# Attention keys and queries: the first heads' half prepared alone, the rest beside the first max products

## The chip, the cores and the metric

The kernel runs on one core of one Trainium2 chip. The metric is the device time of one execution in microseconds (us), the median of several runs. A core has TensorE (PE, matrix products), VectorE (DVE), ScalarE (ACT), GpSimd (POOL) and SyncE (SP), which here only issues DMAs and waits. Sixteen DMA engines move data between HBM, the core's SBUF and back.

## The reference

```python
x = x + attention(layernorm(x), ctx, ctx, tau, delta, Wq, bq, Wk, bk, Wv, bv, Wo, bo)
x = x + one_of_8_experts(layernorm(x))
x = x + windowed_attention(ctx, layernorm(x))
x = x + slot_ffn(layernorm(x))

# attention: x is (1, 2048, 256), ctx is (1, 1601, 256), 16 heads of 16
qh, kh, vh = ((a @ W.T + b).reshape(B, -1, 16, 16) for a, W, b in ...)
scores = einsum('blhe,bshe->bhls', qh, kh) * tau + delta[:, None, None, :]
a = softmax(scores / 4, axis=-1)
out = einsum('bhls,bshd->blhd', a, vh).reshape(B, L, D) @ Wo.T + bo
```

## The kernel before

**Layout of keys and queries.** Each fp32 key and query is cut into three bf16 parts (high, middle, low). A product of two such numbers is then a single bf16 matmul whose contraction holds six groups of 16 rows, one for each pair of parts that counts, three rows for delta and two for the row maximum. So `kst` (k_stack) holds for each of 16 heads 101 rows of 1601 keys, and `qst` (q_stack) for each group of 4 heads the matching rows of a chunk of 512 queries. Getting the parts from the projection's layout (256 features on 2 x 128 partitions) into six 16-row groups for each head moves data between partitions: it is done by DMA, by way of the DRAM tensors `k_parts` and `q_parts`.

**Stages.** (1) A preparation: layer norms of the four chunks of x (`L`), their transposes (`T`), key blocks of 512 columns (`K`, four, the last of 65 columns), query blocks (`Q`, four), 13 value tiles (`V`), condition scalars (`C`), delta's parts (`D`), masks and window products (`M`, `W`, `X`). (2) The *first max products*: the row maxima of the scores of the first 4-head group of chunk 0, in 64 units and 14 more of group 1 (`UNITS + LEAD` = 78): PE writes 128 x 401 scores into one of a ring of 3 banks, DVE reduces them. (3) Four chunks; each is 52 slots (`SLOTS`) of score product, exp and probability-value product, with the next group's max units and the previous chunk's FFN work spread among them by a table of due times (`JOBS`, `places`, `begin`, `go_on`). (4) The slot update and the output.

**The order of the preparation** is written out by hand in the list `START`, which PE, ACT and DVE each walk, doing their share of each step. A `K` or `Q` block has two halves of 128 features (m = 0, 1); each half is two accumulated fp32 products on PE (`project`), two activations on ACT (`block_hi`: the fp32 value, and its bf16 high part), and on DVE three operations (`split`: rest, middle part, low part). The halves of a block go to buffer `part_bufs[b % 2]` in the spaces of alphaT and attn_chunk; SP stores them to `k_parts` or `q_parts` (`store`), and the buffer is free when the store has landed (`wait_stored`). `gather_k` then brings the key columns to their places in `kst`: six DMAs for each block of columns, each of 16 partitions by 16 heads by 512 columns. After the last key block SP issues three DMAs of delta's rows, the last gather, 18 DMAs `load_q` for groups 0 to 2 of the queries, and only then the stores of later query blocks. The first unit waits for all of it:

```python
pe.wait_ge(s["ld_k"], 16 * (2 + 6 * len(k_cols)))
pe.wait_ge(s["ld_delta_k"], 48)
...
for v in range(UNITS + LEAD):
    ...
    max_unit(v % UNITS, 0, v // UNITS)
pe.wait_ge(s["blk_hi"], KT * N_BLOCKS)
pe.wait_ge(s["ld_fill"], N_FILL)
pe.wait_ge(s["ld_expert"], 32)
```

After the units PE waits for the expert weights, which SP may load only when all projections are done, since they overwrite `wqkv`; and each chunk's first score product waits for `m_loaded`, the two max rows that SP writes (`load_m`) after DVE's `max_out`.

Of the kernel before, what the change touches and what calls it, by code (L numbers as in the profile page):

```python
# [10 lines left out]
BF16 = mybir.dt.bfloat16  # L11
# [5 lines left out]
P = 128  # L17
# [7 lines left out]
HG = 4  # L25
# [20 lines left out]
PART_GROUPS = ((0, 0, 3), (3, 1, 2), (5, 2, 1))  # L46
DELTA_ROW = 96
# [7 lines left out]
START = ([("L", 0), ("C", 0), ("K", 0), ("T", 0), ("Q", 0), ("D", 0)] + [("V", i) for i in range(2)] + [("K", 1)]  # L55
         + [("V", i) for i in range(2, 4)] + [("K", 2)] + [("V", i) for i in range(4, 6)] + [("K", 3)]
         + [("V", i) for i in range(6, ST)] + [("L", 1), ("M", 0), ("T", 1), ("L", 2), ("Q", 1), ("T", 2), ("W", 0),
            ("L", 3), ("Q", 2), ("T", 3), ("X", 0), ("Q", 3)])
LAST_K = ("K", ST // 4)
BLOCKS = [step for step in START if step[0] in "KQ"]  # L60

# [99 lines left out]
def build(nc, io):  # L161
    with ExitStack() as ctx:
# [6 lines left out]
        def sem(name):  # L169
# [5 lines left out]
        k_parts = nc.dram_tensor("k_parts", (3, D, S), BF16, kind="Internal").ap()  # L175
# [26 lines left out]
        part_bufs = [raw[:, 0:3 * CT].bitcast(BF16).rearrange("p (m a t) -> p m a t", m=2, a=3)  # L202
                     for raw in (alphaT_raw, attc_flat)]
# [50 lines left out]
        rstd = sb("rstd", [P, TT])  # L254
        neg_half = sb("neg_half", [P, TT])
# [17 lines left out]
        def late(n_rows, *shape):  # L273
# [36 lines left out]
            blk_psum blk_hi blk_parts v_psum v_taken  # L310
            var_ready rstd_ready xn_ready xnT_psum xnT_ready
# [11 lines left out]
        parts_stored = [[sem(f"parts_stored{b}_{m}") for m in range(KT)] for b in range(2)]  # L323
# [75 lines left out]
        def _(sp):  # L399
# [21 lines left out]
            sp.wait_ge(s["consts_set"], 1)
            for r in (MAX_ROW, MAX_ROW + 1):
                sp.dma_start(kst[r:r + 1, :, :], ones_sb[0:H, 0:S]).then_inc(s["ld_k"], 16)
            for g in range(NG):
                sp.dma_start(qst[DELTA_ROW:DELTA_ROW + 3, g, :, :], ones_sb[0:3, :]).then_inc(s["ld_ones"], 16)

            def store(b, kind, i):

                at_col, n = k_cols[i] if kind == "K" else (CT * i, CT)
                dst = k_parts if kind == "K" else q_parts  # L430
                for m in range(KT):
                    sp.wait_ge(s["blk_parts"], KT * b + m + 1)
                    sp.dma_start(dst[:, P * m:P * m + P, at_col:at_col + n].rearrange("a p n -> p a n"),
                                 part_bufs[b % 2][:, m, :, 0:n]).then_inc(parts_stored[b % 2][m], 16)

            def gather_k(b, i):

                at_col, n = k_cols[i]
                for m in range(KT):
                    wait_stored(sp, b, m)  # L440
                for j, _, copies in PART_GROUPS:
                    for a in range(copies):
                        sp.dma_start(kst[16 * (j + a):16 * (j + a) + 16, :, at_col:at_col + n],  # L443
                                     k_parts[a, :, at_col:at_col + n].rearrange("(h e) s -> e h s", h=H))\
                          .then_inc(s["ld_k"], 16)

            for b, (kind, i) in enumerate(BLOCKS):
                store(b, kind, i)
                if b and BLOCKS[b - 1][0] == "K" and BLOCKS[b - 1] != LAST_K:
                    gather_k(b - 1, BLOCKS[b - 1][1])  # L450
                if BLOCKS[b] == LAST_K:
                    sp.wait_ge(s["delta_parts"], 1)
                    for a in range(3):
                        sp.dma_start(kst[DELTA_ROW + a:DELTA_ROW + a + 1, :, :], delta3[:, a, :]).then_inc(s["ld_delta_k"], 16)
                    gather_k(b, i)
                    sp.wait_ge(s["ld_delta_k"], 48)
                    for g in range(3):
                        load_q(sp, g, 0)

                    sp.dma_start(q_parts[:, :, T:T + CT], q_parts[:, :, 0:CT]).then_inc(s["q0_copied"], 16)  # L460
# [52 lines left out]
        def _(pool):  # L513
            pool.memset(neg_half[:], -0.5)
            pool.memset(eps[:], 1e-5)
            pool.memset(neg_big[:], -BIG)
            pool.memset(xn[:, :, D:D + 1], 1.0)
# [3 lines left out]
            def rsqrt(n):  # L521
# [6 lines left out]
            pool.drain()  # L528
            rsqrt(1)
            pool.memset(ones_sb, 1.0).then_inc(s["consts_set"], 1)  # L530
# [3 lines left out]

# [3 lines left out]
                .then_inc(s["ld_encwin"], 16)  # L538
            pool.drain()
# [25 lines left out]
        def _(act):  # L565
# [11 lines left out]
            def block_hi(b, kind, i):  # L577

                n = block_cols(kind, i)
                bias, scale = (qk_bias[:, 1, :], 1.0) if kind == "K" else (qk_bias[:, 0, :], tau[:, 2:3])  # L580
                for m in range(KT):
                    act.wait_ge(s["blk_psum"], KT * b + m + 1)
                    if b:
                        act.wait_ge(s["blk_parts"], KT * (b - 1) + m + 1)
                    act.activation(q32[:, m, 0:n], ps_e[m][:, 0:n], ACT.Identity, bias=bias[:, m:m + 1], scale=scale)
                    if b >= 2:
                        wait_stored(act, b - 2, m)
                    act.activation(part_bufs[b % 2][:, m, 0, 0:n], ps_e[m][:, 0:n], ACT.Identity,
                                   bias=bias[:, m:m + 1], scale=scale).then_inc(s["blk_hi"], 1)

            act.wait_ge(s["masks_ready"], 1)
            for kind, i in START:
                if kind in "KQ":
                    block_hi(BLOCKS.index((kind, i)), kind, i)
                if kind == "T":
                    act.wait_ge(s["xnT_psum"], i + 1)
                    act.copy(xnT[:], ps_m[:, 2:4, :]).then_inc(s["xnT_ready"], 1)  # L597
                if kind == "T" and i + 2 < NC:

                    act.dma_start((xa, xb)[i % 2][:], x_dram[:, TT * (i + 2):TT * (i + 3), :]).then_inc(x_start[i % 2], 16)  # L600
# [865 lines left out]
```

## Time and profile before

| | us |
|---|---|
| median of 3 runs (1205.41 to 1207.88) | 1205.46 |
| the profiled execution | 1201.54 |
| its span | 1199.9 |
| PE / DVE / ACT / POOL busy | 1021.9 / 809.4 / 562.3 / 44.1 |
| first reduce of the max units | 108.07 |
| first score product of chunk 0 | 145.75 |

Start times in the profile count from the start of the span. PE's busy time counts waiting matmuls, so it says little alone. "Issue" of a DMA is the time its queue spent on it; "landing" runs from the issue to the last byte. The chain of waits is followed back from the last instruction.

### The profile page before, as it was taken

The page shows a single profiled execution, that of the slowest core. Times are in us where ns is not written, and L with a number is a line of the kernel's source. Part 1 is how long each engine was busy: PE and PEld are TensorE (multiplying, and loading weights), DVE is VectorE, ACT ScalarE, POOL GpSimd, SP SyncE. Part 2 cuts the span into 40 slices and gives each one's busy share as a digit, 9 for nine tenths or more (in the row PEclk, how much of TensorE's full clock was granted, in tenths as well). Part 3 has the DMA queues.
Part 4 walks back from the last instruction along what each step waited for, and adds up shares of the span by engine and source line. Part 5 has one row for each costly group of instructions (what it writes and reads, how often), then busy time and mean ns, then how long its engine had stood idle before and what let it go on. Part 6 is the DMA issues. An engine that isn't in the chain of part 4 may idle for free.

```text
span 1199.9 us, 13638 instructions
## 1 busy us (share of the span) xinstructions
PE 1021.9 (85%) x4812; PEld 411.0 (34%) x4812; DVE 809.4 (67%) x1820; ACT 562.3 (47%) x1019; POOL 44.1 (4%) x54
## 2 busy tenths in 40 slices
PE   6446999999988998988899989888999898696656
PEld 3322233232333333433433334333333343243424
DVE  4446978787767777777677777776777677644232
ACT  4121066667644545666445556664455466301210
POOL 3110000000000000000000000000000000100000
PEclk9876599999989999999899999998999899978665
DMA  8996000000100000001000000010000000100512
GB/s 248 146 112 220 1 1 14 15 1 14 33 1 14 1 14 1 14 1 49 1 14 1 14 1 14 1 49 1 14 1 14 1 15 1 49 0 1 146 49 70
DMA packets 44238, 40.65 MB, mean 34 GB/s; under 512 B 10109, under 2 KB 42334, under 8 KB 43914
## 3 DMA queue, kind: packets, MB, share of 16 engines
q1 hardware_dynamic: 41594, 38.17, 13.6%
q10 hardware_dynamic: 2496, 1.35, 0.8%
q8 instruction: 38, 0.62, 0.2%
q0 software_dynamic: 80, 0.26, 0.2%
q14 instruction: 30, 0.25, 0.1%
HBM read 29.52 MB, written 10.59 MB: 33 GB/s over the span
## 4 chain that ended last, share of the span: by engine, by line
issue 46%; PE 26%; DVE 11%; DMA 6%; SPq 5%; ACT 2%; DVEq 2%; POOL 2%; POOLq 0%; ACTq 0%
DVE mx L1125 8%; PE ps_o L814 7%; PE ps_e L977 7%; PE ps_m L735 6%; DMA k_parts<-alphaT 2%; SPq L395 2%; DMA k_stack<-q_stack 2%; DMA xres<-in_x 1%; SPq L443 1%; PE ps_m L1040 1%; ACT probs L616 1%; PE ps_m L926 1%; SPq L419 1%; PE ps_m L929 1%; DMA x<-xres 1%
## 5 line engine op out<-in xcount | busy, mean ns | idle before, releaser
L1125 DVE TENSOR_REDUCE mx<-ps_m 128x1 f32<-128x401 f32 x1102 | 578.0, 568 | 203.7 <-PE ps_m L735 196.2
L616 ACT ACTIVATE probs<-ps_e 128x512 f32<-128x512 f32 (+1 forms) x832 | 472.6, 597 | 405.6 <-PE ps_e L977 404.8
L735 PE MATMUL ps_m<-k_stack,q_stack 99*128 99x401 bf16 x1102 | 356.7, 353 | 40.8 <-DVE mx L1125 40.0
L977 PE MATMUL ps_e<-q_stack,k_stack 101*128 101x512 bf16 (+1 forms) x832 | 326.2, 392 | 8.3 <-ACT probs L616 6.2
L814 PE MATMUL ps_o<-probs,v_heads 128*32 128x512 f32 (+1 forms) x1664 | 226.9, 618 | 0.0
L977 PEld LDWEIGHTS ps_e<-q_stack,k_stack 101*128 101x128 bf16 (+1 forms) x832 | 82.6, 99 | 302.1 <-ACT probs L616 207.5
L735 PEld LDWEIGHTS ps_m<-k_stack,q_stack 99*128 99x128 bf16 x1102 | 109.9, 100 | 175.9 <-DVE mx L1125 124.8
L880 PE MATMUL ps_m<-expert_w,xnT 128*128 128x512 f32 x256 | 130.8, 612 | 16.2 <-DVE xb L1254 16.2
L1254 DVE SCALAR_TENSOR_TENSOR xb<-ps_m,hot,xb 128x256 f32<-128x256 f32 x112 | 54.1, 483 | 18.3 <-PE ps_m L880 9.2
L880 PEld LDWEIGHTS ps_m<-expert_w,xnT 128*128 128x128 f32 x256 | 47.7, 196 | 48.3 <-DVE xb L1254 24.7
L814 PEld LDWEIGHTS ps_o<-probs,v_heads 128*32 128x32 f32 (+1 forms) x1664 | 33.0, 108 | 64.7 <-issue 56.1
L626 ACT COPY xnT<-ps_m 128x512 f32<-128x512 f32 x24 | 14.1, 586 | 48.7 <-PE ps_m L832 48.7
L832 PE MATMUL ps_m<-ident,xn 128*128 128x128 f32 x96 | 20.5, 321 | 17.4 <-DVE xn L1117 17.4
L524 POOL TENSOR_TENSOR var_e<-mv,eps 128x4 f32<-128x4 f32 x16 | 3.2, 199 | 698.3 <-DVE mv L1203 651.8
L763 PE MATMUL ps_m<-expert_w,probs 128*128 128x256 f32 (+1 forms) x52 | 13.8, 419 | 14.6 <-DVE v_heads L1087 14.6
L832 PEld LDWEIGHTS ps_m<-ident,xn 128*128 128x128 f32 x96 | 15.5, 170 | 23.4 <-DVE xn L1117 18.6
L723 PE MATMUL ps_e<-probs,expert_w 128*128 128x512 f32 (+1 forms) x32 | 14.5, 601 | 9.8 <-DMA probs<-in_ctxT 9.6
L552 POOL TENSOR_TENSOR xres<-xres,bo 128x1024 f32<-128x1024 f32 x4 | 9.4, 2355 | 357.6 <-DMA xres<-in_x 357.6
L926 PE MATMUL ps_m<-win_v,work 128*128 128x256 f32 x64 | 19.6, 400 | 1.9 <-ACT work L626 1.9
L842 PE MATMUL ps_m<-win_k,xnT 128*128 128x256 f32 x64 | 18.3, 422 | 2.1 <-issue 1.4
L929 PE MATMUL ps_m<-wc,xnT 128*128 128x256 f32 x64 | 19.1, 392 | 0.0
L723 PE MATMUL ps_e<-xnT,expert_w 128*128 128x512 f32 x32 | 16.3, 657 | 3.1 <-ACT xnT L597 3.1
(215 smaller groups left out, 617.3 us busy)
## 6 DMA issues: line engine op xcount, KB each, us to landing
q_stack<-q_parts SPq DMA_DIRECT2D x114, 64.0 KB, 2.2
k_stack<-k_parts SPq DMA_DIRECT2D x18, 256.0 KB, 14.0
q_parts<-attn_chunk SPq DMA_DIRECT2D x6, 384.0 KB, 5.8
expert_w<-in_expert_wT SPq DMA_DIRECT2D x2, 1024.0 KB, 6.0
xres<-in_x SPq DMA_DIRECT2D x4, 512.0 KB, 3.8
x<-xres SPq DMA_DIRECT2D x4, 512.0 KB, 3.2
probs<-x SPq DMA_DIRECT2D x1, 2048.0 KB, 9.7
out<-probs SPq DMA_DIRECT2D x4, 512.0 KB, 2.9
```

What stands on the lines that cost most here:

```text
L395: eng.dma_start(qst[16 * (j + i):16 * (j + i) + 16, g, :, :], src.rearrange("(h e) t -> e h t", h=HG))\
L616: act.activation(probs[0:n, k % 2, h, :], ps_e[h % 2][0:n, :], ACT.Exp).then_inc(s["exp_done"], 1)
L723: mm = pe.matmul(ps_e[m][:, 0:n], wqkv[:, w, k, P * m:P * m + P], src[:, k, at_col:at_col + n], start=(k == 0), stop=(k == KT - 1))
L735: pe.matmul(ps_m[:, (UNITS * n1 + u) % RING, 0:SPLIT], qst[0:MAX_ROW, g, h, P * t:P * t + P], kst[0:MAX_ROW, HG * g + h, QUARTER_START[q]: ...
L814: mm = pe.matmul(ps_o[32 * h:32 * h + 32, :], v_sb[0:n, st, HG * g + h, :], probs[0:n, k % 2, h, :], start=(st == 0), stop=(st == ST - 1))
L832: mm = pe.transpose(bank(name, c)[:, P * t:P * t + P], src[:, t, P * k:P * k + P], ident[:])
L880: mm = pe.matmul(bank(name, c), xnT[:, k, P * t:P * t + P], expert_w[:, k, CT * j:CT * j + CT], start=(k == 0), stop=(k == KT - 1))
L926: pe.matmul(o, aT[:, k, tok:tok + P], win_v[:, k, :], start=(k == 0), stop=False)
L929: mm = pe.matmul(o, xnT[:, k, tok:tok + P], wc[:, KT + k, :], start=False, stop=(k == KT - 1))
L977: pe.matmul(ps_e[h % 2][0:n, :], kst[0:ROWS, HG * g + h, P * st:P * st + n], qst[0:ROWS, g, h, :], start=True, stop=True).then_inc(s["qk_r ...
L1125: dve.tensor_reduce(mx[:, q, col:col + 1], ps_m[:, (UNITS * n1 + u) % RING, 0:SPLIT], AX.X, ALU.max)\
L1254: last = dve.scalar_tensor_tensor(out=xb[:, t, :], in0=bank(f"e{i}", c)[:, D * (e % 2):D * (e % 2) + D], scalar=hot8[:, t, e:e + 1], in1=( ...
```

## The change

Blocks become halves: `BLOCKS` lists the four key blocks with m = 0, chunk 0's two query halves, then the four key blocks with m = 1 and the other queries. The first six (`EARLY`) and 8 of 13 value tiles stay in `START`; the rest goes to `BESIDE`, a list of pairs (number of the max unit, step), walked by PE and DVE ahead of that unit and by ACT and POOL in order. Late halves are split by ACT and POOL, not DVE. Chunks of x are normalised by ACT. Key parts are kept whole in SBUF (m = 0 in the space of `kst`'s last four heads) and moved by 24 DMAs for each group of 4 heads, with no `k_parts`. Delta's parts come before everything else on ACT and, with the window's load and the first norm's scale, before the gathers.

```diff
+PART_ROWS = ((0, 0, 1), (1, 1, 1), (2, 2, 1), (3, 0, 1), (4, 1, 1), (5, 0, 1))
+K_PARTS = HG * len(PART_ROWS)
-START = ([("L", 0), ("C", 0), ("K", 0), ("T", 0), ("Q", 0), ("D", 0)] + [("V", i) for i in range(2)] + [("K", 1)]
...
+N_COLS = (S + CT - 1) // CT
+BLOCKS = ([("K", i, 0) for i in range(N_COLS)] + [("Q", 0, 0), ("Q", 0, 1)] + [("K", i, 1) for i in range(N_COLS)]
+          + [("Q", i, m) for i in range(1, NC) for m in range(2)])
+EARLY = N_COLS + 2
+V_EARLY = 8
+START = [("D",), ("C",), ("K", 0, 0), ("L", 0), ("K", 1, 0), ("N", 0), ("K", 2, 0), ("T", 0), ("K", 3, 0), ("Q", 0, 0), ("Q", 0, 1)]
+START += [("V", i) for i in range(V_EARLY)]
+BESIDE = [(2 + 5 * i, ("K", i, 1)) for i in range(N_COLS)] + [(6 + 5 * i, ("P", "K", i, 1)) for i in range(N_COLS)]
+BESIDE += [(3 + 5 * i, ("V", V_EARLY + i)) for i in range(ST - V_EARLY)]
+for i, v in enumerate((8, 22, 36), 1):
+    BESIDE += [(v, ("L", i)), (v + 6, ("N", i)), (v + 10, ("T", i)), (v + 13, ("Q", i, 0)), (v + 17, ("P", "Q", i, 0)),
+               (v + 18, ("Q", i, 1)), (v + 22, ("P", "Q", i, 1))]
+BESIDE += [(30, ("M",)), (44, ("W",)), (56, ("X",))]
...
@@ sync: after the loads of WkT, ctx 0, x chunk 0, ctx 1 to 3, WqT, WvT and the rows of ones
+            sp.wait_ge(s["delta_parts"], 1)
+            for a in range(3):
+                sp.dma_start(kst[DELTA_ROW + a:DELTA_ROW + a + 1, 0:3 * HG, :], delta3[0:3 * HG, a, :])\
+                  .then_inc(s["ld_delta_k"], 16)
+            def gather_k(g):
+                m, first = g * HG // (P // E), g * HG % (P // E)
+                sp.wait_ge(s["blk_parts"], BLOCK["K", N_COLS - 1, m] + 1)
+                for h in range(HG):
+                    for j, a, copies in PART_ROWS:
+                        sp.dma_start(kst[16 * j:16 * j + 16, HG * g + h, :], k_part[m][a][E * (first + h):E * (first + h) + E, 0:S])\
+                          .then_inc(k_loaded[g], 16)
...
+            gather_k(0)
+            store_q(0, 0)
+            sp.wait_ge(s["ld_delta_k"], 48)
+            sp.wait_ge(q_stored[0], 16)
+            load_q(sp, 0, 0)
+            store_q(0, 1)
             sp.dma_start(xb[:], x_dram[:, TT:2 * TT, :]).then_inc(x_start[1], 16)
+            sp.wait_ge(s["xnT_ready"], 1)
+            sp.dma_start(xa[:], x_dram[:, 2 * TT:3 * TT, :]).then_inc(x_start[0], 16)
+            gather_k(1)
+            load_q(sp, 1, 0)
             for dst, src in const_loads:
                 sp.dma_start(dst, src).then_inc(s["ld_const"], 16)
+            sp.wait_ge(q_stored[1], 16)
+            load_q(sp, 2, 0)
+            sp.dma_start(q_parts[:, :, T:T + CT], q_parts[:, :, 0:CT]).then_inc(s["q0_copied"], 16)
+            gather_k(2)
+            sp.wait_ge(s["xnT_ready"], 2)
+            sp.dma_start(xb[:], x_dram[:, 3 * TT:4 * TT, :]).then_inc(x_start[1], 16)
+            for i in range(1, NC):
                 for m in range(KT):
+                    store_q(i, m)
+            for g in range(2):
+                sp.wait_ge(k_loaded[g], 16 * K_PARTS)
+            for m in range(KT):
+                sp.wait_ge(q_stored[m], 16 * NC)
+            sp.wait_ge(s["ld_k"], 32)
+            gather_k(3)
+            sp.dma_start(kst[DELTA_ROW:ROWS, 3 * HG:4 * HG, :], kst[DELTA_ROW:ROWS, 0:HG, :]).then_inc(k_loaded[3], 16)
             sp.wait_ge(s["fills_set"], 1)
             for dst, src in wo_loads + eb_loads:
                 sp.dma_start(dst, src).then_inc(s["ld_fill"], 16)
...
@@ gpsimd: after delta's first subtraction
             pool.dma_start(enc_win[:], ...)
+            scale_shift(0)
...
+            def rest_of(b):
+                pool.wait_ge(s["blk_parts"], b - 1)
+                pool.wait_ge(s["blk_hi"], b + 1)
+                pool.tensor_tensor(rest[:, b % 2, 0:n], q32[:, b % 2, 0:n], part(b, 0), ALU.subtract).then_inc(s["blk_rest"], 1)
+            def low_of(b):
+                pool.drain()
+                pool.wait_ge(s["blk_mid"], b - EARLY + 1)
+                pool.tensor_tensor(part(b, 2), rest[:, b % 2, 0:n], part(b, 1), ALU.subtract).then_inc(s["blk_parts"], 1)
...
@@ scalar
+                if kind == "N":
+                    act.wait_ge(s["off_ready"], i + 1)
+                    for t in range(TT):
+                        last = act.activation(xn[:, t, 0:D], (xa, xb)[i % 2][:, t, :], ACT.Identity, bias=off[:, t:t + 1],
+                                              scale=rstd[:, t:t + 1])
...
@@ tensor
+            pe.wait_ge(s["ld_k"], 32)
             pe.wait_ge(s["ld_delta_k"], 48)
             pe.wait_ge(s["ld_ones"], 16 * NG)
+            pe.wait_ge(s["v_taken"], V_EARLY)
             for v in range(UNITS + LEAD):
+                for at, now in BESIDE:
+                    if at == v:
+                        step(*now)
...
@@ vector: in normalise(n)
+                if n == 0:
+                    for g in range(2, NG):
+                        dve.wait_ge(k_loaded[g], 16 * (K_PARTS + (g == 3)))
```

## Rows read from the trace of the kernel before

**Rows 1.** Chain of waits, 0 to 170: start us, us, what.
```profile
34.12 16.88 DMA k_parts<-alphaT
...
69.41 18.67 DMA k_stack<-q_stack
```
**Rows 2.** Timeline of DVE and PE: start us, us, engine line op out<-in xcount [idle before].
```profile
108.07 30.93 DVE L1125 TENSOR_REDUCE mx<-ps_m 128x1 f32<-128x401 f32 x64
...
145.75 0.63 PE L977 MATMUL ps_e<-q_stack,k_stack 101*128 101x512 bf16 x1
```
**Rows 3.** Timeline of the SP queue; the us include gaps between the DMAs of a row.
```profile
29.63 2.81 SPq L443 DMA_DIRECT2D k_stack<-k_parts  x6
...
68.16 1.83 SPq L454 DMA_DIRECT2D k_stack<-q_stack  x3
...
88.09 8.68 SPq L395 DMA_DIRECT2D q_stack<-q_parts  x18
...
109.61 1.41 SPq L463 DMA_DIRECT2D expert_b_tiles<-in_expert_b  x4
111.27 0.83 SPq L470 DMA_DIRECT2D expert_w<-in_expert_wT  x2
```
**Rows 4.** Busy by stretch: stretch, length, engines, PEclk, DMA share, GB/s.
```profile
60.00:65.00 5.00, 0.00 (x0) 0.00 (x0) 3.33 (x12) 0.00 (x0) 2.14 (x3) 0.74 1.13 111
...
115.00:120.00 5.00, 5.00 (x11) 1.10 (x11) 5.00 (x11) 0.00 (x0) 0.00 (x0) 0.50 0.59 249
```
**Rows 5.** DMA issues, 0 to 130: out<-in, count, KB each, median us to landing.
```profile
q_stack<-q_parts SPq DMA_DIRECT2D x18, 64.0 KB, 2.2
...
xa<-in_x SPq DMA_DIRECT2D x1, 512.0 KB, 4.2
...
q_stack<-in_fside ACTq DMA_DIRECT2D x1, 100.1 KB, 7.9
```
**Rows 6.** The tile expert_w, 100 to 130.
```profile
DMA to landing us min/median/max: 4.9/6.0/7.0
```
**Rows 7.** The page's table of DMA issues, whole span.
```profile
x<-xres SPq DMA_DIRECT2D x4, 512.0 KB, 3.2
```
**Rows 8.** Timeline of ACT and its queue.
```profile
6.51 0.70 ACTq L575 DMA_DIRECT2D q_stack<-in_fside  x1
...
13.42 1.28 ACT L585 ACT_TABLE_LOAD   x1 [13.42 <-PE ps_e L723]
...
23.02 0.77 ACT L588 ACTIVATE attn_chunk<-ps_e,qk_bias,tau 128x512 bf16<-128x512 f32 x1
23.69 1.52 ACT L603 ACTIVATE q_stack<-q_stack 16x1601 bf16<-16x1601 f32 x1
```
**Rows 9.** Timeline of POOL.
```profile
26.89 3.01 POOL L533 TENSOR_TENSOR expert_w<-q_stack 16x1601 f32<-16x1601 f32 x1 [16.67 <-ACT q_stack L605]
29.85 0.95 POOL L537 DMA_DIRECT2D o_unnormed<-in_ctxT  x1
38.79 1.51 POOL L540 CAST q_stack<-expert_w 16x1601 bf16<-16x1601 f32 x1 [7.99 <-issue]
...
61.12 0.20 POOL L524 TENSOR_TENSOR var_e<-mv,eps 128x4 f32<-128x4 f32 x1 [17.66 <-DVE mv L1111]
61.46 1.03 POOL L526 TENSOR_TENSOR rstd<-var_e,neg_half 128x4 f32<-128x4 f32 x1
```
**Rows 10.** Timeline of PE in the preparation.
```profile
69.25 5.38 PE L723 MATMUL ps_e<-xnT,expert_w 128*128 128x512 f32 x8 [1.10 <-ACT xnT L597]
...
74.47 1.04 PE L754 MATMUL ps_m<-ident,xn 128*128 128x128 f32 x8
75.34 1.89 PE L780 MATMUL ps_m<-o_unnormed,attn_chunk 128*128 128x256 f32 x8
...
97.62 3.60 PE L723 MATMUL ps_e<-xnT,expert_w 128*128 128x512 f32 x8
```
**Rows 11.** Timeline of DVE in the preparation.
```profile
58.67 0.42 DVE L1087 TENSOR_TENSOR v_heads<-ps_m,scratch 65x256 f32<-65x256 f32 x1 [0.44 <-PE ps_m L763]
59.18 1.41 DVE L1108 BATCH_NORM_STATS2 bst<-xb 128x6 f32<-128x256 f32 x4
...
64.44 0.34 DVE L1092 TENSOR_SCALAR scratch<-scratch,win_f 128x256 f32<-128x256 f32 x1
...
67.11 0.15 DVE L1162 TENSOR_TENSOR hbias<-ps_m,b 128x1 f32<-128x1 f32 x1
...
78.18 0.68 DVE L1165 TENSOR_TENSOR win_k<-ps_m,keep 128x512 f32<-128x512 f32 x1
```

More of the change, by code:

```diff
@@ L447, in _ @@
[L447 to L460, printed above, removed]
+            sp.wait_ge(q_stored[1], 16)
@@ L575, in _, with block_hi @@
             act.dma_start(delta_a, io["fside"].partition_broadcast(H)).then_inc(s["ld_delta"], 16)
-            def block_hi(b, kind, i):
-                n = block_cols(kind, i)
+            def block_hi(b):
+                kind, i, m = BLOCKS[b]
+                n = block_cols(b)
                 bias, scale = (qk_bias[:, 1, :], 1.0) if kind == "K" else (qk_bias[:, 0, :], tau[:, 2:3])
[L581 to L589, printed above, removed]
@@ L591, in _ @@
-            act.wait_ge(s["masks_ready"], 1)
-            for kind, i in START:
-                if kind in "KQ":
[L594 to L600, printed above, removed]
+                act.wait_ge(s["blk_psum"], b + 1)
@@ new lines, in block_hi, with block_mid @@
+                need(act, s["blk_rest"], b - 1)
+                act.activation(q32[:, b % 2, 0:n], ps_e[b % 2][:, 0:n], ACT.Identity, bias=bias[:, m:m + 1], scale=scale)
+                if kind == "Q":
+                    need(act, q_stored[m], 16 * i)
+                act.activation(part(b, 0), ps_e[b % 2][:, 0:n], ACT.Identity,
+                               bias=bias[:, m:m + 1], scale=scale).then_inc(s["blk_hi"], 1)
+            def block_mid(b):
+                act.wait_ge(s["blk_rest"], b + 1)
+                act.copy(part(b, 1), rest[:, b % 2, 0:block_cols(b)]).then_inc(s["blk_mid"], 1)
@@ L601, in _, with step @@
+            def step(kind, *args):
+                if kind in "KQ":
+                    block_hi(BLOCK[(kind, *args)])
+                if kind == "P":
+                    block_mid(BLOCK[args])
+                if kind == "C":
+                    act.wait_ge(s["masks_ready"], 1)
                 if kind == "D":
@@ L611, in _ @@
                     act.copy(win_v[:], ps_o[:].rearrange("p (k w) -> p k w", k=KT)).then_inc(s["win_copied"], 1)
+            for now in START:
+                step(*now)
+            for _, now in BESIDE:
+                step(*now)
+            act.wait_ge(q_stored[0], 16 * NC)
             def exp(c, k, h):
@@ L1169, in _ @@
                        .then_inc(s["win_scaled"], 1)
+            for now in START:
+                step(*now)
             for v in range(UNITS + LEAD):
+                for at, now in BESIDE:
+                    if at == v:
+                        step(*now)
                 take_max(v % UNITS, v // UNITS)
```

209 lines of the change are left out of this document (113 added, 96 removed).

## The prediction

> **What bounds the kernel now.** I read the page's 40 slices first: PE is busy at 0.9 or so from the fifth slice to the last few, and at 0.4 to 0.6 in the first four, where the DMA engines are full instead. The stages behind the preparation are not touched, so the question is when chunk 0 starts. The chain of waits of the first 170 us says what the preparation hangs on [rows 1]: one store of key parts of 16.9 us and one set of delta rows of 18.7 us, small transfers that stand behind others in full queues. The timeline then gives the two dates that matter [rows 2]: the first reduce of the max units ends its wait at 108.07, and the first score product of chunk 0 starts at 145.75. Between them lie 78 reduces at 0.48 us each (64 in 30.93), so DVE bounds that stage. Everything after 145.75 stays, so the whole change is worth 145.75 minus the new date.
>
> **What is removed.** The way of the keys by DRAM goes: 2.5 MB written and read again. The rest moves: 10 of 16 half blocks, 5 of 13 value tiles, three norms, masks and window products go beside the units. The new date is no longer DVE's alone, since PE must wait after the units for the expert weights, and SP issues these last. I therefore follow SP.
>
> **Prices on SP.** Issues of DMAs whose two sides differ little in shape take 0.47 us with their gap (6 in 2.81, 18 in 8.68), plain ones of 8 rows 0.35 (4 in 1.41), those from 16 partitions into one 0.61 (3 in 1.83) [rows 3]. A gather of the new kind (16 partitions, one run of 3202 bytes each, both sides alike) isn't in the trace. Its bounds are 0.35 and 0.61; I take 0.40, nearer to the rows of its shape. So 24 of them take 9.6 us of issue.
>
> **Prices of transport.** A group's gather moves 24 x 16 x 3202 B = 1.23 MB. While only the old gathers ran, which also wrote 16 partitions each, the engines were full at 111 GB/s [rows 4]; wide loads reached 249 in the same view. At 111 the group takes 11.1 us, at 249 it takes 4.9; the other end, with reading from SBUF as dear again, is 22 us, an estimate without a row. I take 11.1, the row of the same destination.
>
> The Trainium skill, SBUF — State Buffer, "Door 1: The DMA port swizzle", puts 16 adjacent partitions on 4 of 16 ports and gives 104 GB/s for them. The trace's 111 agrees, and by the page's figure a group would take 11.8 us as an estimate, so that leaving DRAM out would not quicken a gather.
>
> Landings: queries 2.2 us for 64 KB, x 4.2 for 512 KB, fside 7.9 in the crowded start [rows 5]; expert weights 7.0 at most [rows 6]; a store of 512 KB 3.2 [rows 7], of which I take 3.0 for 384 KB.
>
> **Step A, to the first unit.** Delta now comes first. fside lands at 6.51 + 7.9 = 14.4; the table load of 1.3 and two activations of 1.52 follow: 18.8 [rows 8]. POOL subtracts (3.0): 21.8. Then it issues the window's load and drains; before, its next operation came 8.9 us after that issue, in a stretch with full queues [rows 9]. Now the queues are empty by then. Bounds are 2.2 (the query landing) and 8.9; I take 4: 25.8. The norm's scale needs 1.4 and three small operations of 0.34, its date 28.2; cast and subtraction of delta (38.79 to 43.46 before) 4.7 more: 33. Three delta rows 1.8: 34.9. Beside it, from 28.2: the norm on ACT 1.7, block K2 1.4, the transposed copy 1.0, K3 0.6 (estimates from the 0.77 for 512 columns) and K3's split 0.8, together 33.7, so the last early key block hides there by 1 us. Gather 0: issued by 44.5, transported by 46.0. The query store behind it lands at 49.0, six query DMAs are issued by 51.8 and land at **54.0**, the first unit; the early value tiles on PE are done by then. That is 54 us ahead of 108.07.
>
> **Step B, to unit 36.** SP goes on at 51.8: store and two x loads 1.3 (53.1), gather 1 9.6 (62.7), queries 2.8 (65.5), 12 constants at 0.47 (71.1), queries 2.8, the copy 0.5 (74.4), gather 2 (84.0, transported at 85.5), and only then chunk 3 of x, which lands at 85.5 + 4.2 = 89.7. Before, ACT issued that load; moved to SP it stands behind everything named. Its norm is placed at unit 36, and DVE, which walks its list in order, holds all later reduces behind that wait, and PE with them, three units later. The constants, which DVE awaits at unit 30 for the masks, land near 74 and are no obstacle. When is DVE there? 36 reduces 17.3; 5 value tiles at 0.42, two statistics at 1.9, masks 2.8 (64.44 to 67.26): 26.0 in all. On PE a half block takes 1.8 at the full clock (8 matmuls in 3.60; 5.38 where the first part ran at 0.5), transposes 1.04, a window product 1.89 [rows 10]. The ring of 3 banks gives DVE 3 x 0.48 = 1.44 of work meanwhile, so with hand-over a half block costs DVE some 0.85: six such 5.1, value tiles 2.8, two transposes 1.0, a cold clock at first 2.0: 10.9. DVE reaches unit 36 at 54.0 + 26.0 + 10.9 = 91; DVE's own prices are in [rows 11]. So x comes just in time.
>
> **Step C, to the last query store.** The late halves' splits cost DVE nothing now: they run on ACT and POOL, which do little else here, and weigh only for the last half. From unit 36: statistics 1.9, 18 reduces to unit 54 8.6, window masking 1.4, stalls at the half block of unit 40, the window product, the transpose and the half block of unit 49 together 5: 108. Then the last half block: PE 1.8, ACT 1.55, POOL 1.1, ACT 0.6, POOL 1.1, hand-overs 0.8: **115**. POOL's 1.1 is 3.0 us x 512/1601 with an allowance.
>
> **Step D, to chunk 0.** Store issued and landed 3.4 (118.4); gather 3 waits for it because it overwrites the parts' space, 9.6 issued (128.0), 11.1 transported (129.5); one row copy 0.6, five fills 2.4, and the second expert DMA is issued at 131.4 and lands 7.0 later: 138.4. The units themselves end at 108 + 24 x 0.48 + 2 = 121.5, so PE idles 17 us. The max rows are issued behind the expert DMAs and land near 135: hidden. PE starts chunk 0 at **138.6**, at clock 0.5 as before (it was 0.5 there too, as in the stretch of rows 4).
>
> Sum: 138.6 − 145.6 = −7.0 us. On the profiled execution's 1201.54 that is 1194.5; on the median of 1205.46, which lies 3.9 above it, **1198.5**. Chunk 0's new waits for groups 2 and 3 of the keys fall 46 us after its start and cost nothing; without that cover a wait for group 3 would cost up to the 11 us of its transport.
>
> **Rivals.**
> *Gathers dearer (the slower side).* The path holds 96 gather DMAs in four groups, and three of the groups have something waiting for their transport. At 0.61 us each a group takes 14.6: the first unit comes at 58, x chunk 3 at 102, the last store at 126, the expert weights at 154, which is +8: **1214**. The turning point is about 0.52 us for each DMA, by issue or transport. At 22 us of transport it is 175, +29. For it: three rows of 16-partition issues stand at 0.61, and SBUF to SBUF isn't shown. Against: all those at 0.61 end in one partition, and 18 query DMAs of 64 rows each passed at 0.48.
> The Trainium skill, DMA: Bandwidth & Descriptors, "Rules for kernel authors", says that transfers under 64 KB are mostly overhead and wants them made into one. By its 2.0 us fixed cost, were it serial, a group would take some 50 us as an estimate. The trace speaks against serial: 18 landed within 2.2 us of issues 0.48 apart. What remains of the rule is the issue, which I count.
>
> *POOL's wait stays 8.9 us.* Then all of step A is 4.9 later and the rest with it: −2, **1203.4**. For it: the same two instructions. Against: next to nothing is queued then.
>
> *Gathers cheap.* At 0.35 and 249 GB/s chunk 0 starts at 131.5: −14, **1191.4**. The expert weights end it still.
>
> *The change doesn't reach the end at all*, because the units' end bounds: excluded by the sum, 121.5 against 138.4, unless PE stays at clock 0.5 beside the units; then half blocks cost 3.4 and step B and C grow by 8 or so, which ends near 1206. I count it with the second rival.
>
> **How the numbers follow.** My forecast has 0.44, with its own range 1193 to 1203 (0.05 us of issue over 96 DMAs is 5 us). Dearer gathers 0.32, POOL's wait or a cold PE 0.14, cheap gathers 0.10. A change under 0.2% (2.4 us) can't be told from none. Faster: 0.41 of the forecast, 0.10, and 0.04 of the third case: 0.55. Same: 0.03 + 0.07 + 0.03: 0.13. Slower: 0.32. The range leaves out the upper third of the dear gathers and half of the cheap: 1190 to 1219.
>
> **What would show it.** Step A: first reduce at 54, POOL's cast 4 us after its DMA, delta's last part at 33. Prices: gather issues 0.40 apart, 24 of them transported in 11 us at 111 GB/s. Step B: chunk 3 of x lands at 90, DVE's reduce of unit 36 follows its statistics. Step C: last query store at 115. Step D: PE idle from 121 to 138, released by the expert DMA. Then all later stages equal to a few tenths. It would be wrong if PE's clock stays 0.5 from 60 to 110, if a gather's issue is over 0.52, or if something in chunk 0 waits for keys.

## The result, and the profile after

The changed kernel is slower. Its median is 1218.3 us over 4 runs (1214.13 to 1219.76), beside 1205.43 for the kernel before over 4 runs (1198.05 to 1207.88): a ratio of 1.0111, with the interval 1.0061 to 1.0162. The forecast was 1198.5, faster by 7, and the kernel came out slower by 12.9. The time lies at the very edge of the range of 1190 to 1219, and its sign is that of the rival "Gathers dearer", which stood at 1214.

The profiled execution took 1219.76 us. First its page (the span, busy times, and the row of the score products):

```profile
span 1218.2 us, 13760 instructions
...
PE 1016.6 (83%) x4812; PEld 411.6 (34%) x4812; DVE 791.4 (65%) x1774; ACT 575.9 (47%) x1045; POOL 68.2 (6%) x86
...
L1066 PE MATMUL ps_e<-q_stack,k_stack 101*128 101x512 bf16 (+1 forms) x832 | 328.4, 395 | 29.1 <-DMA q_stack<-mrow 21.1
...
k_stack<-k_stack SPq DMA_DIRECT2D x48, 50.0 KB, 2.2
```

One idle time of 21.1 us in 832 score products stands out, released by the DMA of the max rows. A gather lands 2.2 us after its issue, no slower than a query load. The timelines of POOL, DVE, ACT and PE give the dates that answer to [rows 2, 9]; columns as there:

```profile
18.18 3.01 POOL L593 TENSOR_TENSOR expert_w<-q_stack 16x1601 f32<-16x1601 f32 x1 [12.33 <-ACT q_stack L670]
21.14 0.95 POOL L596 DMA_DIRECT2D o_unnormed<-in_ctxT  x1
25.12 0.54 POOL L557 TENSOR_TENSOR var_e<-mv,eps 128x4 f32<-128x4 f32 x1 [3.03 <-DVE mv L1197]
...
29.89 3.01 POOL L602 TENSOR_TENSOR q_stack<-expert_w,q_stack 16x1601 bf16<-16x1601 f32 x1
...
58.78 1.06 DVE L1211 TENSOR_REDUCE mx<-ps_m 128x1 f32<-128x401 f32 x2 [11.14 <-PE ps_m L817]
...
107.05 1.40 DVE L1194 BATCH_NORM_STATS2 bst<-xb 128x6 f32<-128x256 f32 x4 [7.28 <-DMA xb<-in_x]
...
107.99 0.78 ACT L651 ACTIVATE probs<-ps_e,qk_bias,tau 128x512 bf16<-128x512 f32 x1 [8.18 <-DMA q_parts<-probs]
...
134.71 4.41 DVE L1211 TENSOR_REDUCE mx<-ps_m 128x1 f32<-128x401 f32 x9
...
159.31 0.59 PE L1066 MATMUL ps_e<-q_stack,k_stack 101*128 101x512 bf16 x1 [21.07 <-DMA q_stack<-mrow]
```

The units start 49 us earlier than before (58.78 for 108.07) and end near 139.1, as 9 reduces run from 134.71 for 4.41. Chunk 0 starts at 159.31 for 145.75: 13.6 us later, where the medians differ by 12.9. So the loss is there. SP's queue says why. It answers to [rows 3]; the us of a row include the gaps, and alphaT, attn_chunk and k_stack as sources are names of the space in which the key parts lie:

```profile
32.92 2.33 SPq L449 DMA_DIRECT2D k_stack<-q_stack  x3
35.59 15.13 SPq L458 DMA_DIRECT2D k_stack<-k_stack  x24
50.77 0.59 SPq L463 DMA_DIRECT2D q_parts<-probs  x1
53.60 2.68 SPq L420 DMA_DIRECT2D q_stack<-q_parts  x6
...
58.12 15.18 SPq L458 DMA_DIRECT2D k_stack<-k_stack  x24
...
87.19 1.28 SPq L458 DMA_DIRECT2D k_stack<-alphaT  x2
...
100.57 1.86 SPq L458 DMA_DIRECT2D k_stack<-alphaT  x3
102.48 0.58 SPq L484 DMA_DIRECT2D xb<-in_x  x1
...
129.62 0.36 SPq L463 DMA_DIRECT2D q_parts<-k_stack  x1
132.33 1.15 SPq L458 DMA_DIRECT2D k_stack<-alphaT  x2
...
145.53 1.85 SPq L458 DMA_DIRECT2D k_stack<-alphaT  x3
147.43 0.77 SPq L495 DMA_DIRECT2D k_stack<-k_stack  x1
...
151.21 0.83 SPq L502 DMA_DIRECT2D expert_w<-in_expert_wT  x2
152.09 47.58 SPq L507 DMA_DIRECT2D q_stack<-mrow  x4
```

24 gather DMAs take 15.13 us, 0.63 each. The third group runs from 87.19 to 102.43, the fourth from 132.33 to 147.38: four times 15.1 us in which SP does nothing else. The chain of waits names the same: 24.7% of its part in the first 170 us are issues of L458 (the view of the chain, start us, us, what), and among them lie

```profile
102.48 4.49 DMA xb<-in_x
...
129.62 2.50 DMA q_parts<-k_stack
...
152.71 6.47 DMA q_stack<-mrow
```

The max rows land at 159.2 (152.71 and 6.47). They stand in the queue behind the expert weights, whose tile answers to [rows 6]; the second of them, issued at 151.6, lands at 158.9:

```profile
DMA to landing us min/median/max: 5.1/6.2/7.3
```

The windows answer to [rows 4]. While only gathers run, the DMA engines are less than half busy:

```profile
140.00:145.00 5.00, 0.00 (x0) 0.00 (x0) 0.00 (x0) 0.00 (x0) 0.00 (x0) 0.50 0.45 81
```

The two profiled spans differ by 18.3 us, more than chunk 0's 13.6. From the start of chunk 0 to the end it took 1054.1 us before and 1058.9 after. For the first 260 us of that the score products start within 0.6 us of each other; then the two part in steps, where the clock was granted differently: 0.66 at 460 to 470 and 0.76 at 700 to 710 after, and 1.00 at 445 to 455 and 690 to 700, about the same work, before. In the runs below this rest is 1054.0 to 1054.9 (e1, e4, e6) or 1057.9 to 1058.9 (e2, e3, e5, e7, e8). What decides it no run shows. So versions are compared by the start of chunk 0. The medians differ by 12.9 and the date by 13.6, but the interval above allows anything from 7 to 20 us, so this agreement proves little.

### The profile page after: what moved, and what is told of

It is laid out like the page before. It is cut to its first block, busy times and chain, and to the rows that moved or that the text cites. A ratio compares the mean times of both kernels' runs of the same rounds, so it can differ in the third digit from the quotient of the medians.

```text
span 1218.2 us, 13760 instructions
## 1 busy us (share of the span) xinstructions
PE 1016.6 (83%) x4812; PEld 411.6 (34%) x4812; DVE 791.4 (65%) x1774; ACT 575.9 (47%) x1045; POOL 68.2 (6%) x86
## 4 chain that ended last, share of the span: by engine, by line
issue 47%; PE 27%; DVE 9%; SPq 5%; DMA 3%; ACT 2%; POOL 2%; DVEq 2%; POOLq 1%; ACTq 0%
PE ps_o L903 7%; PE ps_e L1066 7%; PE ps_m L817 6%; DVE mx L1211 5%; SPq L458 3%; PE ps_e L803 1%; DMA xres<-in_x 1%; SPq L420 1%; PE ps_m L1129 1%; ACT probs L698 1%; PE ps_m L1015 1%; PE ps_m L1018 1%; POOL xres L616 1%; POOL rstd L559 1%; DMA x<-xres 1%
## 5 line engine op out<-in xcount | busy, mean ns | idle before, releaser
L817 PE MATMUL ps_m<-k_stack,q_stack 99*128 99x401 bf16 x1102 | 347.6, 347 | 61.0 <-DVE mx L1211 48.3
L1066 PE MATMUL ps_e<-q_stack,k_stack 101*128 101x512 bf16 (+1 forms) x832 | 328.4, 395 | 29.1 <-DMA q_stack<-mrow 21.1
L969 PE MATMUL ps_m<-expert_w,xnT 128*128 128x512 f32 x256 | 129.6, 607 | 16.3 <-DVE xb L1346 16.3
L969 PEld LDWEIGHTS ps_m<-expert_w,xnT 128*128 128x128 f32 x256 | 47.0, 194 | 47.6 <-DVE xb L1346 24.7
L921 PE MATMUL ps_m<-ident,xn 128*128 128x128 f32 x96 | 20.7, 323 | 18.2 <-DVE xn L1203 18.2
L803 PE MATMUL ps_e<-probs,expert_w 128*128 128x512 f32 (+1 forms) x32 | 18.3, 717 | 13.5 <-DMA probs<-in_ctxT 8.1
L803 PE MATMUL ps_e<-xnT,expert_w 128*128 128x512 f32 x32 | 19.0, 732 | 1.6 <-issue 1.4
L931 PE MATMUL ps_m<-wo_rows,attn_chunk 128*128 128x256 f32 x64 | 16.2, 383 | 2.1 <-issue 1.4
```

The lines of the kernel that those rows point to most:

```text
L803: mm = pe.matmul(ps_e[b % 2][:, 0:n], wqkv[:, w, k, P * m:P * m + P], src[:, k, at_col:at_col + n], start=(k == 0), stop=(k == KT - 1))
L817: pe.matmul(ps_m[:, (UNITS * n1 + u) % RING, 0:SPLIT], qst[0:MAX_ROW, g, h, P * t:P * t + P], kst[0:MAX_ROW, HG * g + h, QUARTER_START[q]: ...
L921: mm = pe.transpose(bank(name, c)[:, P * t:P * t + P], src[:, t, P * k:P * k + P], ident[:])
L931: mm = pe.matmul(bank(name, c)[:, D * i:D * i + D], rows[:, k, P * t:P * t + P], weights[:, k, :], start=(k == 0), stop=(k == KT - 1))
L969: mm = pe.matmul(bank(name, c), xnT[:, k, P * t:P * t + P], expert_w[:, k, CT * j:CT * j + CT], start=(k == 0), stop=(k == KT - 1))
L1066: pe.matmul(ps_e[h % 2][0:n, :], kst[0:ROWS, HG * g + h, P * st:P * st + n], qst[0:ROWS, g, h, :], start=True, stop=True).then_inc(s["qk_r ...
```

## The experiments

Ratios are to the kernel before, timed on the same chip (1204.64 us in the first four, 1205.75 in the last four). "Chunk 0" is the start of the first score product in the profiled execution: 159.31 after the change. As a line number shifts with an edit, a row is known by its tiles.

**e1_split3: half of the last gather from ACT's queue**

```diff
+            def gather_k(g, heads=range(HG)):
...
-            gather_k(3)
+            gather_k(3, range(2))
...
             act.wait_ge(q_stored[0], 16 * NC)
+            act.wait_ge(q_stored[1], 16 * NC)
...
+            for h in range(2, HG):
+                for j, a, copies in PART_ROWS:
+                    act.dma_start(kst[16 * j:16 * j + 16, 3 * HG + h, :], k_part[1][a][E * (HG + h):E * (HG + h) + E, 0:S])\
+                       .then_inc(k_loaded[3], 16)
```

> Changed kernel, but the 24 DMAs of the last keys' gather (group 3) are issued 12 by SP and 12 by ACT, side by side. Theory A (what is late is the issue: 0.63 us for each gather DMA in one queue): the 15.1 us of that gather become 7.6, chunk 0's first score product comes at 151.8 instead of 159.3, the time falls by 7.5 us. Theory B (the transport to 16 partitions runs at its limit of about 81 GB/s and SP's issue only follows it): the rate stays at 81 GB/s, the last gather DMA lands no earlier, chunk 0 within 1 us of 159.3.

Measured: 1210.72 us, ratio 1.0054 (1.0036 to 1.0073), chunk 0 at 154.10, 5.2 us earlier. The 24 DMAs went out between 131.76 and 141.89, in 10.1 us, and no longer at an even pace. Two stretches of this run, columns as in [rows 4]:

```profile
135.00:140.00 5.00, 2.66 (x6) 0.52 (x5) 3.53 (x8) 0.00 (x0) 0.00 (x0) 0.50 0.91 112
140.00:145.00 5.00, 0.00 (x0) 0.00 (x0) 0.00 (x0) 0.00 (x0) 0.00 (x0) 0.50 0.97 120
```

What follows: the same bytes into the same partitions pass at 112 to 120 GB/s when two queues issue them, with the DMA engines 0.91 to 0.97 busy, and at 81 when one does, with the engines half idle. With one queue the issue is the limit. With two, each queue's 12 DMAs stretch over 10.1 us, 0.84 each, beside nearly full engines: the transport is the likelier limit then, but no run separates it. So the gain is 5 us and not the 7.6 that halved issue alone would give.

**e2_m_first: max rows ahead of the last gather, fills and expert weights**

```diff
-            gather_k(3)
...
-            for k in range(KT):
-                sp.dma_start(expert_w[:, k, :], io["expert_wT"][k]).then_inc(s["ld_expert"], 16)
             wait_taken(sp, "m", 0)
...
             load_m(0)
...
+            gather_k(3)
...
+            for k in range(KT):
+                sp.dma_start(expert_w[:, k, :], io["expert_wT"][k]).then_inc(s["ld_expert"], 16)
             chunk_loads(0, False)
...
-            pe.wait_ge(s["ld_fill"], N_FILL)
-            pe.wait_ge(s["ld_expert"], 32)
...
             def chunk(c):
+                if c == 1:
+                    pe.wait_ge(s["ld_fill"], N_FILL)
+                    pe.wait_ge(s["ld_expert"], 32)
```

All of SP's block from the waits ahead of the last gather to the expert weights moves as it stands.

> Changed kernel, but after the last query store SP first writes group 0's two max rows, and only then issues group 3's gather, the fills and the expert weights; PE waits for fills and expert weights ahead of chunk 1 instead of chunk 0. Theory A (all of SP's queue behind the units is the delay, none of it is needed that early): chunk 0 starts as soon as the units and max rows allow, at 139 to 140 instead of 159.3, so 19 to 20 us less than the changed kernel and some 6 less than the kernel before (ratio 0.995). Theory C (chunk 0 needs those transfers soon, or their 2.3 MB beside it slow it): the gain is given back within chunk 0, and the dates of the second and third pair of max rows lie less than 10 us ahead of the changed kernel's.

Measured: 1195.3 us, ratio 0.9912 (0.9881 to 0.9942), chunk 0 at 138.00: 21.3 us earlier than after the change, and the spans differ by 21.4 (1196.8 for 1218.2). The edit takes out both PE's wait for the weights and what the max rows were queued behind. No run separates the two, but in the trace after the change the weights land at 158.9 and the max rows at 159.2, so that either, left in place, would have held chunk 0 there. Its SP queue:

```profile
134.76 1.16 SPq L493 DMA_DIRECT2D q_stack<-mrow  x2
136.17 1.16 SPq L458 DMA_DIRECT2D k_stack<-alphaT  x2
...
155.09 1.71 SPq L525 DMA_DIRECT2D expert_w<-in_expert_wT  x2
...
177.16 1.21 SPq L493 DMA_DIRECT2D q_stack<-mrow  x2
```

What follows: the last gather, five fills and the expert weights, 21 us of queue, are needed by nothing in chunk 0's first part. Issued behind its start they are hidden wholly, and the queue is free again long before the next max rows, which end at 178.4, 21 us ahead of the changed kernel's (199.7): theory C is out. The 13 us lost by the change and 8 more lay in the order of the queue and in PE's wait for its last entry.

**e3_x3_first: chunk 3 of x ahead of the third gather**

```diff
-            gather_k(2)
             sp.wait_ge(s["xnT_ready"], 2)
             sp.dma_start(xb[:], x_dram[:, 3 * TT:4 * TT, :]).then_inc(x_start[1], 16)
+            gather_k(2)
```

> Changed kernel, but chunk 3 of x is loaded ahead of group 2's gather instead of behind it. It lands near 92 instead of 107. Theory A1 (DVE's wait of 7.3 us for x is what holds the second half of the units): the units end 7 us earlier, at 132, and chunk 0 starts 7 us earlier. Theory A2 (ACT waits until 108 for the store of the first late query half, which stands behind the same gather, and holds the norm of chunk 3 behind it): reduce 36 comes at 100, but the last query half moves by less than 2 us and the time by less than 2 us.

Measured: 1217.61 us, ratio 1.0092 (1.006 to 1.0124), chunk 0 at 157.96, 1.35 earlier. x was issued at 87.09, DVE passed unit 36 at 100.26 without a wait for x, and yet little came of it, for ACT waited on for the store of a query half, which was issued behind the gather still (timelines of SP and ACT):

```profile
87.09 0.64 SPq L483 DMA_DIRECT2D xb<-in_x  x1
...
103.52 0.58 SPq L463 DMA_DIRECT2D q_parts<-probs  x1
...
106.33 0.78 ACT L651 ACTIVATE probs<-ps_e,qk_bias,tau 128x512 bf16<-128x512 f32 x1 [5.46 <-DMA q_parts<-probs]
```

**e4_x3_stores: the query stores of the second column block ahead of it too**

```diff
-            gather_k(2)
             sp.wait_ge(s["xnT_ready"], 2)
             sp.dma_start(xb[:], x_dram[:, 3 * TT:4 * TT, :]).then_inc(x_start[1], 16)
-            for i in range(1, NC):
+            for m in range(KT):
+                store_q(1, m)
+            gather_k(2)
+            for i in range(2, NC):
```

> As the kernel with x ahead of group 2's gather, and both query stores of chunk 1 ahead of it too, so SP starts that gather near 92 instead of 87.2. Both A1 and A2: neither DVE nor ACT waits there any more, the last query store comes at 122 to 123 instead of 129.6, chunk 0 at 152, the time falls by 7 us. A theory in which the work beside the units itself (PE, DVE, POOL) sets the last query half's date: no change, within 2 us.

Measured: 1207.43 us, ratio 1.0022 (1.0001 to 1.0044), chunk 0 at 150.96, 8.35 earlier; the last store went at 121.46 for 129.62. What follows from e3 and e4: two things waited behind the third gather and ended within a microsecond of each other (DVE's 7.28 and ACT's 8.18 us of idle time above). Taking the first away gives 1.35, both 8.35; the second alone was not tried.

**e5_both: e2 and e4 in one**

```diff
-            gather_k(2)
...
+                store_q(1, m)
+            gather_k(2)
...
-            gather_k(3)
...
             load_m(0)
...
+            gather_k(3)
```

> Max rows, chunk 0 first, expert weights later (as in the second experiment) together with chunk 3 of x and the query stores of chunk 1 ahead of group 2's gather (as in the fourth). Theory A (one chain: SP's order, then the units' end): the two gains add, since the second experiment made the units' end the start of chunk 0 (138.0) and the fourth moved that end by 8 us: chunk 0 at 130, ratio to the kernel before 0.984. Theory D (once the queue is off the chain, max rows or key loads of group 1 bound it instead): chunk 0 not before 135, ratio over 0.988.

Measured: 1188.47 us, ratio 0.9867 (0.9841 to 0.9894), chunk 0 at 129.55. 21.3 and 8.35 add up to 29.7, and 29.8 came: the two faults lie one behind the other on the path.

**e6_share0: e5, and the last 8 DMAs of the first gather from ACT's queue**

```diff
-                for h in range(HG):
-                    for j, a, copies in PART_ROWS:
...
+                for h, j, a in pieces[:16] if g == 0 else pieces:
...
                 step(*now)
+            act.wait_ge(s["blk_parts"], BLOCK["K", N_COLS - 1, 0] + 1)
+            for h, j, a in [(h, j, a) for h in range(HG) for j, a, copies in PART_ROWS][16:]:
+                act.dma_start(kst[16 * j:16 * j + 16, h, :], k_part[0][a][E * h:E * h + E, 0:S]).then_inc(k_loaded[0], 16)
```

> The kernel of both changes, and of group 0's 24 gather DMAs the last 8 are issued by ACT, whose own work ends at 40. From the first experiment: two queues together move 120 GB/s where one moved 81, so the gather takes 10.2 us instead of 15.1, the first unit comes at 54 instead of 58.8, and all dates behind it 5 us earlier: chunk 0 at 125, ratio 0.980. Theory D (a later transfer, such as constants or group 1's keys, has its own date and takes the gain back): less than 2 us.

Measured: 1182.73 us, ratio 0.9805 (0.9782 to 0.9828), chunk 0 at 127.01. The two queues, and a stretch in which both issue:

```profile
36.16 11.12 SPq L458 DMA_DIRECT2D k_stack<-k_stack  x16
...
39.37 1.45 ACTq L695 DMA_DIRECT2D k_stack<-k_stack  x2
40.84 4.59 ACTq L695 DMA_DIRECT2D k_stack<-k_stack  x6
```

```profile
40.00:45.00 5.00, 3.44 (x16) 2.74 (x15) 4.14 (x9) 0.81 (x2) 0.00 (x0) 1.00 0.80 113
```

The first reduce came at 55.37 (59.01 in e5), 3.6 us earlier, and chunk 0 2.5 earlier, half of the 5 forecast: beside ACT's issues SP's took 0.70 us each and not 0.63. The medians differ by 5.7 and the spans by 6.4. Of the spans' 6.4, 3.9 lie behind the start of chunk 0 (1057.9 us to the end in e5, 1054.0 here), where the granted clock differs. The same stretch in e5 and in e6:

```profile
675.00:685.00 10.00, 9.71 (x36) 2.69 (x37) 5.87 (x12) 4.19 (x8) 0.00 (x0) 0.66 0.00 0
...
675.00:685.00 10.00, 7.57 (x42) 2.49 (x42) 9.30 (x26) 5.20 (x11) 1.21 (x2) 1.00 0.00 1
```

So 2.5 us are the shared gather's, and the rest isn't shown to be. This is the fastest version of all, 23.0 us under the kernel before.

**e7_dram24: the last gather's 24 DMAs unchanged in shape, read from DRAM**

```diff
+        k_parts = nc.dram_tensor("k_parts", (3, P, S), BF16, kind="Internal").ap()
...
+                if i == 1:
+                    for a in range(3):
+                        sp.dma_start(k_parts[a], k_part[1][a][:, 0:S]).then_inc(k_stored, 16)
...
-            gather_k(3)
...
+                    sp.dma_start(kst[16 * j:16 * j + 16, 3 * HG + h, :], k_parts[a, E * (HG + h):E * (HG + h) + E, :])\
+                      .then_inc(k_loaded[3], 16)
```

> Changed kernel, but the key parts of the upper heads are also stored to DRAM (3 DMAs behind the query stores of chunk 1), and group 3's 24 gather DMAs read from there, with the same number, shape and destination. It measures the issue alone. Theory K (the price goes with the kind: SBUF on both sides costs 0.63 us): they are issued 0.43 to 0.47 apart, 10.5 to 11.3 us in all, chunk 0 some 4 us earlier. Theory S (it goes with the shape, 16 rows of an odd 3202 bytes): still 0.63 apart, chunk 0 within 1 us.

Measured: 1215.46 us, ratio 1.0078 (1.0056 to 1.01), chunk 0 at 157.16. In one run, on one queue, stand both kinds, each 16 partitions of 3202 bytes:

```profile
36.57 15.14 SPq L460 DMA_DIRECT2D k_stack<-k_stack  x24
...
134.25 11.31 SPq L502 DMA_DIRECT2D k_stack<-k_parts  x24
```

0.63 us each from SBUF, 0.47 from DRAM. At one shape the price goes with where the source lies, and this is what the forecast had wrong. It does not say that shape is free: in the trace after the change the three delta rows, also SBUF to SBUF, take 0.78 each (2.33 for 3) and two max rows 0.58 in e2. One queue moved 112 GB/s here, with the DMA engines no busier (0.43) than at 81 (0.45); a stretch of the gather from DRAM:

```profile
140.00:145.00 5.00, 0.17 (x1) 0.00 (x0) 1.04 (x3) 0.00 (x0) 0.00 (x0) 0.50 0.43 112
```

The three added stores cost some 2 us of the queue ahead of it (last query store at 131.54 for 129.62), so that 3.8 us of shorter issue gave 2.1 at chunk 0.

**e8_dram6: e5, groups 2 and 3 by way of DRAM in 6 DMAs each**

```diff
-            gather_k(2)
...
+            for a in range(3):
+                sp.dma_start(k_parts[a], k_part[1][a][:, 0:S]).then_inc(k_stored, 16)
+            sp.wait_ge(k_stored, 48)
+            for j, a, copies in PART_ROWS:
+                sp.dma_start(kst[16 * j:16 * j + 16, 2 * HG:3 * HG, :],
+                             k_parts[a, 0 * HG * E:1 * HG * E, :].rearrange("(h e) s -> e h s", h=HG))\
+                  .then_inc(k_loaded[2], 16)
```

Group 3 is read in the same way, from the rows HG * E on.

> The kernel of both changes, but groups 2 and 3 are gathered by way of DRAM in 6 DMAs each instead of 24 (3 stores more). SP issues 33 DMAs less. Theory A (issues cost only on the chain, and these two gathers are off it now): chunk 0 within 1 us of the kernel of both changes, the ratio the same within its interval. Theory E (48 DMAs cost by themselves, by traffic beside PE and DVE): 2 us or more faster.

Measured: 1186.78 us, ratio 0.9832 (0.9807 to 0.9857), chunk 0 at 128.46, 1.1 before e5, at the edge of what theory A allows; the spans are 1187.3 and 1187.4. SP's queue at the two gathers:

```profile
100.40 2.66 SPq L493 DMA_DIRECT2D k_stack<-k_parts  x6
...
126.58 2.78 SPq L529 DMA_DIRECT2D k_stack<-k_parts  x6
```

The issue of a group fell from 15.1 to 2.7 us and the time stayed within its interval. Once nothing urgent waits behind these two gathers, their price hardly matters. A dear issue costs time only through the order of the queue.

## Why the prediction was wrong

**The step that failed is "Prices on SP".** It took 0.40 us for a gather between the bounds 0.35 and 0.61, "nearer to the rows of its shape", and it measured 0.63, above both bounds and above the turning point of 0.52 that the rival named. 96 x 0.23 = 22 us of queue were missing, and chunk 0 came 20.7 us later than forecast (159.3 for 138.6). The rows had hinted at it: the six gathers at 0.47 and the 18 query loads at 0.48 read from DRAM, while the three rows that went from SBUF to SBUF stood at 0.61 [rows 3]. I sorted them by shape, as "those from 16 partitions into one"; e7 shows that the source counts. The rival, which set 0.61 for each, had 58, 102, 126 and 154 for the first unit, x, the last store and the expert weights, and measured were 58.8, 107.0, 129.6 and 158.9. Its mechanism was the right one. That the time still fell inside the stated range is no merit: the range reached that far only for this rival. (A slip beside it: the sum takes 145.6 for the old date of 145.75.)

Step by step, forecast and measured:

```
                                forecast   measured
delta's last part done             33        32.9
first gather issued                44.5      50.7
first unit (reduce)                54.0      58.8
DVE at unit 36                     91        99.8
chunk 3 of x lands                 89.7     107.0
last query store issued           115       129.6
store landed, gather 3 starts     118.4     132.3
gather 3 issued                   128.0     147.4
units end                         121.5     139.1
expert weights land               138.4     158.9
max rows land                     135       159.2
chunk 0                           138.6     159.3
```

**Step A** met its dates in part by luck. POOL's next operation came 4.0 us after its DMA's issue (21.14 to 25.12; I had taken 4 between 2.2 and 8.9 [rows 9]), and the delta parts fell on their date. But the row names DVE's statistics of x as what ended POOL's wait, a wait that step A didn't have; for the DMA itself the 4.0 is only an upper bound. That is enough to put the rival "POOL's wait stays 8.9" out. The miss of 4.8 us is gather 0: its issue ended 6.2 later, 5.5 by its price and 0.7 by a later start at 35.6, which followed the split of the last early key block (it had 1 us to spare in the forecast, and one of DVE's operations took 2.09 us, as shown at the end). 1.4 came back, since a transport that keeps up with its issues adds nothing at the end.

**Step B.** x came 17.3 us late: gather 1 started 5.0 late, gathers 1 and 2 add 11.2, the constants and query loads between them took 2.2 more than forecast, and 1.1 came back. DVE took 41 us from the first reduce to unit 36 where I had worked out 37: an error of 4 that x's delay covered. The clock is part of it. The case "PE stays at clock 0.5" failed, but PE was below the full clock in places (0.73 at 95 to 100, beside the two stretches here):

```profile
60.00:65.00 5.00, 4.64 (x11) 2.09 (x10) 1.41 (x4) 1.26 (x2) 1.06 (x1) 0.64 0.83 234
...
85.00:90.00 5.00, 2.18 (x8) 0.64 (x6) 3.54 (x9) 3.64 (x7) 3.20 (x6) 1.00 0.81 179
```

Two half blocks on PE in such stretches took 3.6 and 2.6 us (1.9 at the full clock), and one set of transposes at 93.3 took 1.9 (1.0): 3.4 us more, where I had 2.0 for a cold clock. And the constants were an obstacle after all. The last landed at 89.4 and not near 74, and DVE waited for it at the masks:

```profile
89.41 0.35 DVE L1178 TENSOR_SCALAR scratch<-scratch,win_f 128x256 f32<-128x256 f32 x1 [0.86 <-DMA attn_chunk<-in_L_W_aT]
```

The rest of the 4 wasn't traced. What e3 gives when DVE's wait for x goes is 1.35 us, for a reason that no step had: ACT's own wait for a query store queued behind the same gather. I listed what stood behind the third gather as one item, x, and it was two.

**Step C**, from x's landing to the last store, was 22.6 us for 25.3: 2.7 shorter than forecast.

**Step D** had the right shape: the units end, PE idles (21 us for my 17) and the tail of SP's queue ends it. "Max rows near 135: hidden" was wrong: they are issued behind 2 MB of weights in the same queue and landed 6.5 us after issue, 0.3 us behind the weights. It cost a few tenths, as the weights bound at the same moment, but it put two waits where I saw one. The step summed this tail and did not ask which of its parts chunk 0 needs; e2 shows that 21.3 us lay in that.

**Transport** at 111 GB/s was no term at all: at 0.63 us for each issue one queue offers 81. With two queues the rate came near to it (112 to 120 in e1, 113 in e6), and with one queue from DRAM too (112 in e7). The Trainium skill, SBUF — State Buffer, "Door 1: The DMA port swizzle", gives 104 GB/s for 16 adjacent partitions; the runs lie 8 to 15% above it. That the ports are what holds the rate no run shows: the six DMAs of a head go to six different sets of 16 partitions. The Trainium skill, DMA: Bandwidth & Descriptors, "Rules for kernel authors", spoke against transfers under 64 KB. I kept of it the issue alone and then priced that too low. The rule pointed to the side that came, through 0.63 us of issue each; the landings, 2.2 us, overlapped. e8, with four pieces in each DMA, spends 2.7 us where 24 small ones spend 15.1, but that shows in the time only where something waits behind them.

**Confirmed:** e2's span moves by 21.4 for a date that moves by 21.3, and no product of chunk 0 waited for keys of the late groups. Not confirmed: "all later stages equal to a few tenths" held for 260 us; the whole rest took 4.8 us longer than before, and the granted clock differs in the stretches where the two part.

## What to carry to other kernels

Price a DMA's issue from a row with the same source and destination memory, and where the trace has only one such row, take it before a row that has the shape alone. Then walk the single queue in order and write beside every entry when its data is needed: here gathers, fills and weights in front of something urgent cost their whole issue time, and behind it next to nothing. Where two things wait behind the same entry, taking one away tells little (1.35 of 8.35 us).

## What the runs showed of the hardware

- A DMA of 16 partitions with 3202 bytes each took 0.63 us of SP's queue from SBUF to SBUF and 0.47 from DRAM to SBUF, in one run (e7). Those from SBUF landed 2.2 us after their issue, and the next issue didn't wait for it.
- One queue moved 81 GB/s of these from SBUF, with the DMA engines 0.45 busy; two queues 112 to 120, at 0.91 to 0.97 (e1); one queue from DRAM 112, at 0.43 (e7).
- A DMA of 4 KB issued right behind 2 MB on the same queue landed after 6.5 us; in e2, with nothing right ahead of it, after 1.7.
- DVE's subtraction of two tiles of SBUF took 2.47 us at 19.27 and 2.09 at 31.36, where it took 0.66 to 0.69 at other times. Both times POOL was in a subtraction of 3.01 us (18.18 to 21.19 and 29.89 to 32.90), and both ended 0.55 us behind it. So did one in the kernel before, of 1.11 us, behind POOL's subtraction of 26.89 to 29.90 [rows 9]. Three rows of the kernel after, and the last of the kernel before:

```profile
19.27 2.47 DVE L1139 TENSOR_TENSOR work<-work,k_stack 128x512 f32<-128x512 f32 x1 [3.38 <-ACT k_stack L651]
...
24.94 0.66 DVE L1139 TENSOR_TENSOR work<-work,k_stack 128x512 f32<-128x512 f32 x1
...
31.36 2.09 DVE L1139 TENSOR_TENSOR work<-work,k_stack 128x512 f32<-128x512 f32 x1 [4.46 <-ACT k_stack L651]
...
29.34 1.11 DVE L1052 TENSOR_TENSOR work<-work,alphaT 128x512 f32<-128x512 f32 x1 [2.74 <-ACT alphaT L588]
```

The pattern repeats, but no run took POOL's operation away.
